# Value projections of an attention + gated-FFN layer: one chunk per slot, in its own slot

### Which function is being tuned?

```python
q = x @ Wq + bq                              # x: 32768 tokens x 1024, 16 heads of 64
kv = (x @ Wdown + bdown) @ Wup + bup         # latent of 256, then keys and values per head
k, v = split(kv.reshape(B, T, 16, 128), 2)
q, k, v = heads(q), k, v                     # rope on q and k turns head by head of one token
att = softmax(einsum('bthd,btgd->bthg', q, k) / 8)    # heads against heads of ONE token
a = einsum('bthg,btgd->bthd', att, v) @ Wout + bout
x = layernorm(x + a)
x = layernorm(x + (silu(x @ wg.T / 127) * (x @ wu.T / 127)) @ wdn.T / 127)   # 3072 hidden
```

### Which lines change?

The values of chunk c are now projected in slot c up to chunk 8. Slots 8, 12, 16 and 20 project two chunks each, so that values run one to four slots ahead after that and slots 28 to 31 have none, as before. In a slot's lists, q2 moves ahead of the values (they go into the second group), k4 is evicted by VectorE and k6 by ScalarE (the other way round before), the special cases of slots 0 to 3 go, and VectorE's order of evictions among its other work is the same in all slots. SyncE fetches values back in the slot after they were stored (up to slot 8), before it stores the next ones. The load of `bout` moves from SyncE to the end of GpSimd's first loads, and the 24 loads of gate weights begin in slot 3 rather than 2.

```diff
 HALVES = [
-    ([("lat", 0, 0), ("lat", 1, 0)], [("q", 0, 0), ("v", 0, 0), ("v", 0, 1)]),
-    ([("q", 1, 0), ("v", 1, 0), ("v", 1, 1)], [("q", 2, 0), ("q", 3, 0)]),
-    ([("q", 4, 0), ("k", 0, 0), ("k", 1, 0)],
-     [("v", 2, 0), ("q", 5, 0), ("k", 2, 0), ("v", 2, 1), ("k", 3, 0)]),
-    ([("q", 6, 0), ("k", 4, 0), ("k", 5, 0)],
-     [("k", 6, 0), ("q", 7, 0), ("k", 7, 0), ("v", 3, 0), ("v", 3, 1)]),
+    (["lat0", "lat1"], ["q0", "v", "v"]),
+    (["q1", "q2"], ["v", "q3", "v"]),
+    (["q4", "k0", "k1"], ["v", "q5", "k2", "v", "k3"]),
+    (["q6", "k4", "k5"], ["k6", "q7", "k7", "v", "v"]),
 ]
...
+TWICE = (8, 12, 16, 20)
+VLAST = NCH - 1 - len(TWICE)
+VSLOT = sorted(list(range(VLAST + 1)) + list(TWICE))
 def slots():
     plan, n = {}, 0
     for i in range(-1, NCH):
-        st = i // 4 + 1
-        first, then = [], []
+        chunks = [c for c in range(NCH) if VSLOT[c] == i]
         if i == -1:
-            first = [(0,) + u for u in HEADS]
+            first, then = HEADS, []
         elif i == 0:
-            first = [(0,) + u for u in VALUES[:4]] + [(1,) + u for u in HALVES[0][0]]
-            then = [(1, "q", 0, 0)]
-        elif i == 1:
-            first = [(1, "q", 1, 0)] + [(0,) + u for u in VALUES[4:]]
-            then = [(1,) + u for u in HALVES[1][1]]
-        elif i == 2:
-            first = [(1,) + u for u in HALVES[2][0]]
-            then = [(1, "v", 0, 0), (1, "q", 5, 0), (1, "v", 0, 1), (1, "k", 2, 0), (1, "v", 1, 0),
-                    (1, "k", 3, 0), (1, "v", 1, 1)]
-        elif i == 3:
-            first = [(1,) + u for u in HALVES[3][0]]
-            then = ([(1, "k", 6, 0), (1, "q", 7, 0), (1, "k", 7, 0)] +
-                    [(1, "v", a, b) for a in (2, 3) for b in range(2)])
-        elif st < NST:
-            first = [(st,) + u for u in HALVES[i % 4][0]]
-            then = [(st,) + u for u in HALVES[i % 4][1]]
...
+            first, then = ["v", "v", "lat0", "lat1"], ["q0"]
+        elif i <= VLAST:
+            first, then = HALVES[i % 4]
+        else:
+            first, then = [], []
+        if len(chunks) == 2:
+            then = then + ["v", "v"]
+        values = iter([(c // 4, "v", c % 4, b) for c in chunks for b in range(2)])
...
 def on_act(st, kind, a):
...
-    return (kind == "q" and a != 3) or (kind == "k" and a not in (3, 6))
+    return (kind == "q" and a != 3) or (kind == "k" and a not in (3, 4))
...
# VectorE, in its eviction of values
-                        if c >= 4 and b == 0:
+                        if c >= 2 and b == 0:
                             ve.wait_ge(d_vs[(c - 2) % 4], 128 * ((c - 2) // 4 + 1))
-                        ve.tensor_tensor(values_of(c)[:, b * 512:(b + 1) * 512], PR[n % 4][:, :],
+                        ve.tensor_tensor(vtok[c % 2][:, b * 512:(b + 1) * 512], PR[n % 4][:, :],
...
# SyncE
-                values_out(0)
-                sp.dma_start(bout[:, :], bout_d[:, :]).then_inc(d_bo, 16)
                 for i in range(NCH + 4):
-                    if i < NCH:
+                    if i == VSLOT[8] + 1:
+                        values_in(VSLOT[8])
+                    if VSLOT[8] < i < NCH:
                         values_in(i)
...
-                    if 0 < i < NCH:
+                    if 0 < i <= VSLOT[8]:
+                        values_in(i - 1)
+                    if i < NCH:
                         values_out(i)
                     if i == 12:
...
# GpSimd
+                gp.dma_start(bout[:, :], bout_d[:, :]).then_inc(d_bo, 16)
...
-                    if c < 2:
-                        gp.wait_ge(d_vs[c + 2], 128)
...
-                    if 2 <= i < 26:
-                        m = i - 2
+                    if 3 <= i < 27:
+                        m = i - 3
```

More of the change, by code:

```diff
@@ L48 @@
 HALVES = [
[6 rows of a table removed]
-]
-HEADS = ([("lat", 0, 0), ("lat", 1, 0)] + [("k", a, 0) for a in range(8)] +
-         [("q", a, 0) for a in range(8)])
-VALUES = [("v", a, b) for a in range(4) for b in range(2)]
+    (["lat0", "lat1"], ["q0", "v", "v"]),
+    (["q1", "q2"], ["v", "q3", "v"]),
+    (["q4", "k0", "k1"], ["v", "q5", "k2", "v", "k3"]),
+    (["q6", "k4", "k5"], ["k6", "q7", "k7", "v", "v"]),
+]
+HEADS = ["lat0", "lat1"] + [f"k{a}" for a in range(8)] + [f"q{a}" for a in range(8)]
+TWICE = (8, 12, 16, 20)
+VLAST = NCH - 1 - len(TWICE)
+VSLOT = sorted(list(range(VLAST + 1)) + list(TWICE))
 def slots():
@@ L66, in slots @@
     for i in range(-1, NCH):
-        st = i // 4 + 1
-        first, then = [], []
+        chunks = [c for c in range(NCH) if VSLOT[c] == i]
         if i == -1:
-            first = [(0,) + u for u in HEADS]
+            first, then = HEADS, []
         elif i == 0:
-            first = [(0,) + u for u in VALUES[:4]] + [(1,) + u for u in HALVES[0][0]]
-            then = [(1, "q", 0, 0)]
-        elif i == 1:
-            first = [(1, "q", 1, 0)] + [(0,) + u for u in VALUES[4:]]
-            then = [(1,) + u for u in HALVES[1][1]]
-        elif i == 2:
-            first = [(1,) + u for u in HALVES[2][0]]
-            then = [(1, "v", 0, 0), (1, "q", 5, 0), (1, "v", 0, 1), (1, "k", 2, 0), (1, "v", 1, 0),
-                    (1, "k", 3, 0), (1, "v", 1, 1)]
-        elif i == 3:
-            first = [(1,) + u for u in HALVES[3][0]]
-            then = ([(1, "k", 6, 0), (1, "q", 7, 0), (1, "k", 7, 0)] +
-                    [(1, "v", a, b) for a in (2, 3) for b in range(2)])
-        elif st < NST:
-            first = [(st,) + u for u in HALVES[i % 4][0]]
-            then = [(st,) + u for u in HALVES[i % 4][1]]
[L88 to L91, removed]
+            first, then = ["v", "v", "lat0", "lat1"], ["q0"]
[6 more added lines that the diff above has]
+        values = iter([(c // 4, "v", c % 4, b) for c in chunks for b in range(2)])
+        both = []
+        for u in first + then:
+            if u == "v":
+                both.append((n,) + next(values))
+            else:
+                both.append((n, i // 4 + 1, u[:-1], int(u[-1]), 0))
+            n += 1
+        plan[i] = both[:len(first)], both[len(first):]
     return plan
@@ L209, in build_nc @@
         lat = [lat0, lat1]
-        def values_of(c):
-            return x1[c - 2] if c in (2, 3) else vtok[c % 2]
         bq, bk, bdl = bias[:, 0:16], bias[:, 16:32], bias[:, 32:34]
@@ L707, in _ @@
                             pick_odd(i, b)
-                    for u in early[:1]:
-                        evict(*u)
-                    if i >= 0:
+                    if i < 0:
+                        for u in early:
+                            evict(*u)
+                    else:
                         largest(i)
-                    for u in early[1:]:
-                        evict(*u)
+                        for u in early:
+                            evict(*u)
                     if i >= 1:
@@ L726, in _ @@
                         turn(i - 1, 3)
[L728 to L744, removed]
+                    for u in late[:1]:
+                        evict(*u)
+                    if i >= 3:
+                        spread(i - 3)
+                    for u in late[1:2]:
+                        evict(*u)
+                    if i >= 3:
+                        scale_of(i - 3)
+                    for u in late[2:]:
+                        evict(*u)
                     for n in last:
@@ L806, in values_out @@
                                 for t in range(2):
-                                    sp.dma_start(rows[b, t], values_of(c)[2 * b + t:128:8, :].rearrange(
+                                    sp.dma_start(rows[b, t], vtok[c % 2][2 * b + t:128:8, :].rearrange(
                                         "p (g d) -> p g d", d=64)).then_inc(d_vs[c % 4], 16)
```

### What does the profiler show before the change?

How to read it: one execution, slowest core, us unless ns; L and a number is a source line. 1 busy time by engine, 2 the same in 40 slices (tenths; PEclk the granted TensorE clock), 3 DMA queues, 4 the chain that set the end, 5 groups by cost and what they waited for, 6 DMA issues and landing times.

```text
span 1437.2 us, 25333 instructions; the slowest of 8 cores (1427.6 to 1437.2 us)
## 1 busy us (share of the span) xinstructions
PE 1366.6 (95%) x8960; PEld 688.7 (48%) x8960; DVE 549.3 (38%) x960; ACT 388.3 (27%) x734; POOL 303.8 (21%) x481
## 2 busy tenths in 40 slices
PE   6669998999999999999999999999999999999996
PEld 4446665556644444444444444444444444444442
DVE  2547887788886222213112222221222222122122
ACT  2335565556663111111111111111111111111111
POOL 3226665666668100001000000100000000000000
PEclk9979999999999999999999999999999999999998
DMA  9977679877888912002001200300120030010011
GB/s 145 140 136 155 143 168 142 180 145 157 172 185 161 172 45 72 0 16 83 20 1 60 59 1 18 88 12 1 59 60 0 23 96 0 1 59 30 0 37 52
DMA packets 145897, 111.27 MB, mean 77 GB/s; under 512 B 109168, under 2 KB 109168, under 8 KB 145776
## 3 DMA queue, kind: packets, MB, share of 16 engines
q1 hardware_dynamic: 127776, 76.08, 20.9%
q0 software_dynamic: 18000, 33.56, 15.6%
HBM read 100.69 MB, written 33.55 MB: 93 GB/s over the span
## 4 chain that ended last, share of the span: by engine, by line
PE 86%; DVE 4%; SPq 3%; DMA 3%; issue 3%; ACT 1%; POOL 1%; DVEq 0%; POOLq 0%; ACTq 0%
PE S L434 23%; PE PR L390 22%; PE PR L403 22%; PE S L372 7%; PE PR L283 5%; SPq L807 2%; PE PR L274 2%; PE PR L295 1%; PE S L356 1%; PE PR L303 1%; DMA wupk<-wupk 1%; PE S L338 1%; SPq L819 1%; DVE Sc L609 1%; DVE st L655 1%
## 5 line engine op out<-in xcount | busy, mean ns | idle before, releaser
L403 PE MATMUL PR<-x1Tb,wu 128*128 128x512 bf16 x1536 | 362.9, 379 | 0.0
L390 PE MATMUL PR<-x1Tb,wg 128*128 128x512 bf16 x1536 | 362.9, 379 | 0.0
L434 PE MATMUL S<-wdn,h 128*128 128x512 bf16 x1536 | 332.8, 379 | 0.0
L682 DVE TENSOR_TENSOR h<-PR,sil 128x512 bf16<-128x512 f32 x192 | 132.8, 692 | 499.3 <-PE PR L403 499.2
L534 ACT ACTIVATE sil<-PR 128x512 bf16<-128x512 f32 x192 | 114.6, 597 | 571.8 <-PE PR L390 571.7
L434 PEld LDWEIGHTS S<-wdn,h 128*128 128x128 bf16 x1536 | 150.3, 98 | 181.2
L390 PEld LDWEIGHTS PR<-x1Tb,wg 128*128 128x128 bf16 x1536 | 150.2, 98 | 180.9
L403 PEld LDWEIGHTS PR<-x1Tb,wu 128*128 128x128 bf16 x1536 | 150.1, 98 | 181.0
L1025 POOL TENSOR_TENSOR vep<-mv,bias_sb 128x1 f32<-128x1 f32 x32 | 6.1, 189 | 912.8 <-DVE mv L793 912.8
L781 DVE SCALAR_TENSOR_TENSOR r<-S,x1k 128x512 f32<-128x512 f32 x64 | 44.3, 692 | 231.1 <-PE S L434 231.1
L283 PE MATMUL PR<-xT,wq 128*64 128x256 bf16 x2048 | 122.5, 275 | 0.4 <-issue 0.3
(11 more groups left out here) (58 smaller groups left out, 728.7 us busy)
## 6 DMA issues: line engine op xcount, KB each, us to landing
xk<-x SPq DMA_DIRECT2D x32, 512.0 KB, 5.0
y<-r SPq DMA_DIRECT2D x32, 512.0 KB, 2.7
xT<-xt POOLq DMA_DIRECT2D x32, 256.0 KB, 7.3
V<-v_s SPq DMA_DIRECT2D x32, 256.0 KB, 4.0
x_s<-x SPq DMA_DIRECT2D x32, 256.0 KB, 5.3
x1k<-x_s SPq DMA_DIRECT2D x32, 256.0 KB, 2.6
v_s<-vtok SPq DMA_DIRECT2D x240, 32.0 KB, 3.1
wg<-wg POOLq DMA_DIRECT2D x24, 256.0 KB, 5.9
```

Source lines behind the costliest of these rows:

```text
L390: mm = pe.matmul(PR[2 * n % 4][:, :], wg[:, m * 1024 + j * 128:m * 1024 + (j + 1) * 128], x[:, j * 512:(j + 1) * 512], start=(j == 0), sto ...
L403: mm = pe.matmul(PR[(2 * n + 1) % 4][:, :], wu[:, m * 1024 + j * 128:m * 1024 + (j + 1) * 128], x[:, j * 512:(j + 1) * 512], start=(j == 0 ...
L434: mm = pe.matmul(DB[n % 4], h[:, o:o + 128], wdn[:, k * 1024 + hf * 512:k * 1024 + (hf + 1) * 512], start=(j == 0), stop=(j == MT - 1))
L682: ve.tensor_tensor(h[:, o:o + 512], PR[(2 * n + 1) % 4][:, :], sil[n % 2][:, :], ALU.mult).then_inc(v_h, 1)
```

### What were the times without the change?

| what | value |
|---|---|
| time, median of 3 (range) | 1434.58 us (1433.3 to 1435.49) |
| profiled execution: its time, span of its slowest core | 1438.86 us, 1437.2 us |
| TensorE busy | 1366.6 us, 95% |
| VectorE / ScalarE / GpSimd busy | 549.3 / 388.3 / 303.8 us |
| chain that ended last: TensorE / VectorE / SyncE's queue / DMA | 86% / 4% / 3% / 3% |
| TensorE busy, 50 to 75 us and 75 to 100 us | 17.10 and 14.35 of 25 us |
| granted TensorE clock, 50 to 75 us and 75 to 100 us | 0.87 and 0.72 of full |
| share of the 16 DMA engines in use, 50 to 75 us and 75 to 100 us | 0.91 and 0.70 |
| TensorE / VectorE busy, 175 to 200 us | 24.92 / 21.27 of 25 us |

### Did it help?

New time over old: 1.0069, so slower.

The changed kernel takes 1446.61 us (median; before 1434.58): 1.0069 of the time before, with a 95% interval of 1.005 to 1.0088. It is slower by about 10 us, where 12 us less were forecast. The median is over five executions, two of them in a slow state of the chip, in which the cores of one die show a lower clock; the ratio compares the fast ones alone (1442.07 to 1446.61 us). The profiled execution took 1446.61 us; its slowest core, core 5, spans 1445.0 us, and the mean of the eight spans is 1437.9 us against 1431.4.

What follows compares the result with a forecast made beforehand. Waits on HBM and stores were to bound slots 0 to 3, TensorE from slot 4, VectorE close behind. Minus 20 and plus 7.6 us made minus 12 to 13: 1422 us, range 1411 to 1432.

Steps and rivals of the forecast that it cites:

- The start: Slots 0 to 3: half of the value work leaves them; waits, projections and clock together were to give minus 20 us.
- the two long waits: TensorE in slots 0 to 3: 7.89 us for values from HBM, 8.51 for an eviction; about 13 of 16.4 to go.
- The 4 us for eight projections: Slots 0 to 3: eight value projections leave, two of them taking 1.04 us, so 4 us less.
- the 3 us for the clock: Slots 0 to 3: without the long stand the clock should not fall to 0.72, estimated at 3 us.
- the strongest way to the other side: First slots each wait for just-in-time values; start gains only 2 us, doubled slots' 10 us stay: 1443 us; slower had 0.07.
- the sides other than faster: Outcomes for the whole kernel's time: within 0.2% with chance 0.08, slower with chance 0.07.
- The doubled slots: Slots 8, 12, 16, 20: two more value projections and two evictions each, 1.4 us a slot, 5.6 in all.
- The transposes of slot 12: SyncE in slot 12: eight more stores ahead of the first transposes put the load of xk some 4 us later.
- The new order of projections: q1, q2 ahead of the weighing should hide about 0.5 us in some slots, minus 2 us.

### Why was the prediction wrong?

The kernel became slower by 0.69% (about 10 us), and the main cause is that in slots 4 to 11 TensorE waits for values that were stored only just before. Before the change the values of chunk 4 and all later ones were projected two to four slots ahead of their own slot. Now those of chunks up to 8 are projected in it, those of the next five one slot ahead, and TensorE weighs them two slots on; eight stores, their landing in HBM and a fetch lie in between. On the slowest core TensorE stands 3.15 us in slot 6 and 4.46 in slot 10, and behind both an output projection runs at 0.57 to 0.59 of the clock and takes about 6 us where 3.6 are normal. Fetching from chunk 4 on the values of two slots ago, with the same transfers and projections, brought the time from 1.0069 of the kernel before to 0.9989; slots 4 to 11 got 7.5 us back on the mean of the cores. The start, which was to pay for everything, also gained 6.6 us less than forecast, and a longer row of DMA issues in slot 12 cost more than forecast.

Point by point, in the order of the prediction's sum:

- The start, forecast at minus 20 us, gave 13.4 on the mean. That the two long waits there hang on stores of values was right; that most of both would go, 13 us, was the step that failed: TensorE stood 20.5 us in slots 0 to 3 before and 13.5 after, 7 us less. The wait for an eviction (8.0 us on the mean) went. A wait for values as long as the one in slot 2 now stands one slot later on seven of eight cores, for the next chunk (8.35 us against 7.89 on the slowest cores, 7.0 against 7.6 on the mean). Chunk 1's stores are now issued in its own slot, land 8.3 us after the last issue, and the fetch takes 4.6 us more. And the wait for x at the start of slot 0 grew by 1.6 us. The 4 us for eight projections and the 3 us for the clock came nearly whole: TensorE's busy time in these slots fell by 6.3 us, from 43.9 to 37.6, of which about 2 us are the clock's by estimate (6.3 less eight projections of 0.52 us). The mean granted clock of these slots rose from 0.82 to 0.88; behind the wait that stayed it was low still, and the output projection there took 6.06 us.
- The values after slot 3 had no term in the sum at all. The text saw just-in-time values as the strongest way to the other side, but only for the first slots, and gave the sides other than faster 0.15 together. It should have been walked through slot by slot: the last store's landing plus the fetch, 3.3 and 7.0 us for the values weighed in slot 6, must fit, with the issue of eight stores, between the eviction and the weighing. On the slowest core the trip took 15.5 us from the first store's issue, and TensorE was ready after 12.7. For slot 10 there is also the order on SyncE: in slot 8, the first with two chunks, sixteen stores took 12.3 us, and chunk 8's fetch stood behind the stores of chunk 9. Putting that fetch between the two chunks' stores took slots 8 to 11 from 53.5 to 50.1 us, so 3.4 of the 7.5 us are that order. The Trainium skill, page "DMA: Bandwidth & Descriptors", section "Two DMAs through the same engine are not ordered", says that a DMA that reads what another wrote has to be issued behind the first one's completion. The trace agrees: SyncE waits for the stores, and chunk 1's fetch goes out at 76.28 us, right behind the landing of its last store.
- The doubled slots, forecast at 5.6 us, were about right. Eight more projections put into the kernel before, in slots 8, 12, 16 and 20, cost 0.37% (0.18 to 0.56), 5 us of the slowest core and 3 us on the mean of the cores. Where nothing else stands, a doubled slot costs 1.2 to 1.3 us, against 1.4 forecast.
- The transposes of slot 12, forecast at 4 us more, cost 6 to 8: slots 12 to 19 lost 8.9 us, of which two doubled slots are 0.6 (what the eight more projections cost there in the kernel before) to 2.6 (without anything to hide behind). The mechanism and the delay were those foreseen. SyncE issued sixteen stores and eight transposes in a row of 23.5 us (19.4 before, with eight stores), the load of xk came behind them, GpSimd's longest wait for it grew from 6.7 to 11.2 us on the mean of the cores (8.6 and 11.9 on the slowest), and TensorE stood in turn. The delay cost more than its own length: TensorE now stood 2.1 to 4.9 us for an eviction in slot 15 on all eight cores, before 1.1 to 4.0 us on five, and on the slowest core the two projections of the latent behind that wait took 5.9 us where 3.6 are normal. The row also held up chunk 13's fetch (2.68 us of waiting in slot 15), but with that fetch moved ahead of the transposes the slots gained nothing. With plain loads for the transposes 7 us of these slots came back, of which up to 2.2 may have been lost in the kernel before already (there slots 12 to 19 take 96.6 us, and twice slots 8 to 11 is 94.4).
- The new order of projections, forecast at minus 2 us, brought nothing on the whole: slots 24 to 27, where no values are doubled, took 47.3 us against 47.2. What was foreseen did happen in slot 25, where the wait ahead of the weighing fell from 1.27 to 0.50 us and the slot from 12.5 to 11.7. But slot 26 has a new wait of 0.96 us at the same place and grew from 11.4 to 12.3. Why it moved there isn't shown.

Added up on the mean of the cores: 13.4 us gained in slots 0 to 3; lost 8.8 in slots 4 to 11 (7.5 of them the waits for values), 8.9 in slots 12 to 19 (most of them the row with the transposes) and 1.4 in slots 20 to 23. That is 6 us lost; the mean span grew by 6.5, and the time by about 10, since the slowest core sets it: in the profiled executions the slowest core lost 7.1 us up to slot 27. Why the waits fall so unevenly on the eight cores isn't shown.

### What carries over to other kernels?

Work that is moved later to relieve a crowded start loses the lead that it had, and the lead is what kept its trip through HBM out of sight: before such a move, walk one item from eviction over issue, landing and fetch to its use, in every slot and not only in the first. SyncE worked its list of DMAs in order here, so two batches put into one slot pushed back everything behind them, also transfers that have nothing to do with them. And a gain on a part where one wait hides another is worth only the difference: of two waits at the start one went, and the other came back a slot later at nearly the same length.

### What did the hardware show that was not expected?

- The clock behind short stands: behind 3.15 and 4.46 us of waiting in a stretch that is otherwise nearly full, the granted clock was 0.57 and 0.59 for 7 us; behind a wait of 2.68 us in slot 15 it was 1.00, and the output projection took 3.61 us. The length alone doesn't settle it: on core 3 a wait of 3.30 us in slot 6 was followed by an output projection of 3.63 us, on core 1 one of 2.63 us in slot 10 by one of 5.3 us. So a wait can cost nearly twice its own length: in slot 6, 3.15 us and 2.85 more in the two products behind it (the weighing 1.06 us for 0.64, the output projection 6.04 for 3.61). The slow stretch is at the clock level of 1.2 GHz, half of the full one.

```profile
122.26 0.64 PE L348 MATMUL S<-PT,V 128*64 128x128 bf16 x16 [3.30 <-DMA V<-v_s]
122.83 3.63 PE L364 MATMUL S<-wout,avn 128*128 128x512 bf16 x16
...
242.43 0.64 PE L348 MATMUL S<-PT,V 128*64 128x128 bf16 x16 [2.68 <-DMA V<-v_s]
243.08 3.61 PE L364 MATMUL S<-wout,avn 128*128 128x512 bf16 x16
```

The first two rows are core 3, the others core 5.
- The same 128 KB cost SyncE 1.4 us as a transpose and 0.5 us as a plain load (11.13 and 3.95 us for eight; in the kernel before, 14.02 us for the same eight transposes), and the load of xk behind it went out 7.3 us later for it.
